# A transformer block on one core: the first feed-forward pair one group sooner in the input norm, its weights loaded third, the low-rank products first and the weight column sums moved

## The chip, the core and the metric

One NeuronCore of one Trainium2 chip runs the kernel. Its engines work side by side, each through its own list of instructions: TensorE (PE, matrix products into the PSUM banks), VectorE (DVE), ScalarE (ACT), GpSimd (POOL) and the DMA queues, here mainly that of SyncE (SP). They are kept in order by semaphores alone. The metric is the device time of one execution in microseconds.

## What is computed

The input x has 4 batches of 1024 tokens with 128 channels. It is normalised per token (xn) and goes through two branches, which are added to it.

```python
xn = layernorm(x)
# attention branch
Wm  = W_attn + (A_attn @ B_attn).reshape(384, 128)      # low-rank addition
xa  = batchnorm(xn @ Wm.T) * gamma + beta               # statistics over all 4096 tokens
q, k, v = split(xa);  y = softmax(causal(q @ k.T / sqrt(128))) @ v
y   = (y @ W_proj.T) @ (W_proj + A_proj @ B_proj).T
# feed-forward branch, weights rounded to -1, 0, 1 by their mean absolute value
h   = gelu(xn @ absmean(W_fc).T)                        # 512 wide
f   = layernorm(h) * ln_w + ln_b;  f = f @ absmean(W_pf).T
out = x + y + f
```

The statistics of the batch norm are not taken from the 4096 x 384 projections. They come from the 128 x 129 Gram matrix of xn and the combined weights, so the attention branch can start only when all tokens are normalised and that small algebra is done.

## The kernel before

Tokens are cut into 32 tiles of 128; four tiles make a group (8 groups), two a feed-forward pair (16 pairs). Everything is one hand-written order of instructions per engine, with counting semaphores between the engines. There are two parts that matter here.

**The fill, to about 36 us.** SyncE loads x in six blocks (LN_BLOCKS, four of 4 tiles and two of 8), with the feed-forward weight w_fc ahead of block 4, and then the rest of the weights. For each block VectorE takes the statistics (ln_block, L607), GpSimd raises to the power -1/2 and makes the offsets (ln_norm, L316), and ScalarE and GpSimd share the tiles to be scaled. ln_products(g) on TensorE (L824) transposes the four tiles of group g into bank 5 or 6 and adds them to the Gram matrix in bank 7. It waits for `xlo_done` at g - 1. ScalarE copies the transposed group to f16 (x_hi), VectorE takes the rest (x_low, L589). Between these lie:

- the ternary weights: ScalarE sums absolute values (weight_sum), TensorE adds them over the partitions (`thr_sum`), VectorE makes the threshold and quantises (threshold, quantise, L594 to L605), giving wq_fc and wq_pf;
- the first pairs of the feed-forward: ffn_up (two f16 products a tile, L863 and L864), gelu and g_high on ScalarE, f_stats on VectorE (L636), split_low on GpSimd (L346, `e_split` from e minus its f16 half);
- the low-rank weights: GpSimd spreads the columns of the low-rank factor into az (every third column), TensorE adds three products against it (L876) and two identity products with the plain weights (L897, L900), ScalarE copies the sum out, TensorE transposes it (L934);
- the second feed-forward weight: w_ln on GpSimd (L381), its column sums on TensorE (L927), w_centred on VectorE (L680), w_hi on ScalarE (L493), w_lo on GpSimd (L386).

**The stream, from about 35 us.** STREAM lists pairs 5 to 15, the queries and values, and the attention units. At each step TensorE does the up products of a pair and the down products of the pair five steps back (ffn_down, L904). Pair 0 goes down only when w_hi and w_lo are there. On GpSimd the batch-norm vector (nine small operations, L391 to L400) stands behind split_low(4). ScalarE scales two weights with it (L508, L509) ahead of pair 8, then folded_weights on TensorE (L945, first line L951) makes the matrices for queries and values, and VectorE finds their maxima.

An engine takes its instructions strictly in the written order. `wait_ge` stops all that stands behind it on the same engine.

## Time and profile before

| | us |
|---|---|
| median of 3 runs | 140.71 |
| lowest and highest | 140.51, 141.36 |
| profiled execution | 141.26 |
| its span, first to last instruction | 139.5 |
| TensorE busy in the span | 126.9 (91%) |
| ScalarE, GpSimd, VectorE busy | 113.2, 112.9, 107.5 |
| chain that ended last: TensorE, GpSimd, VectorE | 74%, 7%, 6% |

The span runs from the first to the last instruction; the rest of the execution's time lies around it. Times inside the trace count from the span's start. A busy share is no bound by itself: the chain of waits, followed back from the last instruction, tells which engine was waited for at each moment. A timeline row gives start, length, engine, line, operation, operands and how many instructions are merged, and in brackets how long the engine had been idle before it and for whom. Fp32 products appear as two passes each.

### The profile page before, as it was taken

The page shows a single profiled execution, that of the slowest core. Times are in us where ns is not written, and L with a number is a line of the kernel's source. Part 1 is how long each engine was busy: PE and PEld are TensorE (multiplying, and loading weights), DVE is VectorE, ACT ScalarE, POOL GpSimd, SP SyncE. Part 2 cuts the span into 40 slices and gives each one's busy share as a digit, 9 for nine tenths or more (in the row PEclk, how much of TensorE's full clock was granted, in tenths as well). Part 3 has the DMA queues.
Part 4 walks back from the last instruction along what each step waited for, and adds up shares of the span by engine and source line. Part 5 has one row for each costly group of instructions (what it writes and reads, how often), then busy time and mean ns, then how long its engine had stood idle before and what let it go on. Part 6 is the DMA issues. An engine that isn't in the chain of part 4 may idle for free.

```text
span 139.5 us, 3859 instructions
## 1 busy us (share of the span) xinstructions
PE 126.9 (91%) x1381; PEld 101.3 (73%) x1381; DVE 107.5 (77%) x366; ACT 113.2 (81%) x184; POOL 112.9 (81%) x110
## 2 busy tenths in 40 slices
PE   5759999994997899999999999999999799998990
PEld 5659866772785687777778778787778567886980
DVE  0799699919788877997998599499599686795652
ACT  4089889867999789999959998998979978999500
POOL 7388839994998999999999997698994979699400
PEclk9999999999999999999999999999999999999999
DMA  4997003099597399999999999999999999998725
GB/s 133 246 306 277 0 5 75 6 175 194 95 142 149 64 193 175 168 143 210 188 119 222 189 169 190 177 120 214 194 124 219 229 157 189 224 190 172 171 78 152
DMA packets 76418, 22.47 MB, mean 161 GB/s; under 512 B 67888, under 2 KB 76080, under 8 KB 76400
## 3 DMA queue, kind: packets, MB, share of 16 engines
q1 hardware_dynamic: 75504, 21.64, 87.2%
q10 hardware_dynamic: 896, 0.59, 1.5%
q8 instruction: 11, 0.18, 0.5%
q14 instruction: 7, 0.06, 0.1%
HBM read 3.35 MB, written 2.10 MB: 39 GB/s over the span
## 4 chain that ended last, share of the span: by engine, by line
PE 74%; POOL 7%; DVE 6%; DMA 5%; ACT 3%; issue 2%; SPq 0%; DVEq 0%; POOLq 0%; ACTq 0%
PE banks L834 6%; PE banks L991 6%; PE banks L992 5%; PE banks L993 5%; PE banks L1024 5%; PE banks L1015 5%; PE banks L1016 5%; PE banks L917 4%; PE banks L922 4%; PE banks L918 4%; PE banks L831 4%; PE banks L863 3%; PE banks L864 3%; POOL e_split L355 3%; DMA x_sb<-x_dram 2%; DMA eT<-e_split 2%
## 5 line engine op out<-in xcount | busy, mean ns | idle before, releaser
L355 POOL TENSOR_TENSOR e_split<-e,e_split 128x1024 f16<-128x1024 f32 (+1 forms) x35 | 72.3, 2078 | 8.2 <-ACT e L539 7.1
L539 ACT ACTIVATE e_split<-banks,nbias,amax 128x1024 f16<-128x1024 f32 (+7 forms) x32 | 25.4, 840 | 5.9 <-DVE nbias L755 5.9
L751 DVE TENSOR_REDUCE nmax<-banks 128x1 f32<-128x1024 f32 (+7 forms) x32 | 23.0, 752 | 9.2 <-PE banks L994 9.2
L539 ACT ACTIVATE e<-banks,nbias,amax 128x1024 f32<-128x1024 f32 (+7 forms) x32 | 25.4, 846 | 0.0
L641 DVE BATCH_NORM_STATS2 fst<-e 128x6 f32<-128x512 f32 x32 | 20.5, 681 | 2.1 <-ACT e L448 2.0
L1015 PE MATMUL banks<-u_hi,eT 128*128 128x129 f16 x144 | 19.6, 220 | 0.8 <-DMA eT<-e_split 0.5
L1016 PE MATMUL banks<-u_lo,eT 128*128 128x128 f16 x144 | 19.6, 219 | 0.0
L448 ACT ACTIVATE e<-banks 128x512 f32<-128x512 f32 x32 | 17.3, 596 | 1.3 <-PE banks L864 1.3
L917 PE MATMUL banks<-w_hi,eT 128*128 128x128 f16 x128 | 17.7, 219 | 0.0
L918 PE MATMUL banks<-w_lo,eT 128*128 128x128 f16 x128 | 17.7, 219 | 0.0
L456 ACT ACTIVATE e_split<-e 128x1024 f16<-128x1024 f32 x16 | 16.9, 1054 | 0.4
L991 PE MATMUL banks<-xT_hi,qT_hi 128*128 128x512 f16 (+3 forms) x48 | 15.6, 326 | 1.1 <-DVE qT_lo L736 1.1
L992 PE MATMUL banks<-xT_lo,qT_hi 128*128 128x512 f16 (+3 forms) x48 | 15.6, 326 | 0.0
L993 PE MATMUL banks<-xT_hi,qT_lo 128*128 128x512 f16 (+3 forms) x48 | 15.4, 326 | 0.0
L1015 PEld LDWEIGHTS banks<-u_hi,eT 128*128 128x128 f16 x144 | 14.0, 98 | 1.9 <-issue 0.6
L1016 PEld LDWEIGHTS banks<-u_lo,eT 128*128 128x128 f16 x144 | 14.1, 98 | 0.0
L917 PEld LDWEIGHTS banks<-w_hi,eT 128*128 128x128 f16 x128 | 12.5, 98 | 2.1 <-DVE x_sb L653 0.8
L863 PE MATMUL banks<-wq_fc,xT_hi 128*128 128x512 f16 x32 | 12.2, 381 | 1.9 <-ACT e L448 1.9
L1024 PE MATMUL banks<-u_hi,eT 128*128 128x129 f16 x144 | 13.4, 220 | 0.2 <-DMA eT<-e_split 0.2
L918 PEld LDWEIGHTS banks<-w_lo,eT 128*128 128x128 f16 x128 | 12.5, 98 | 1.1
L434 ACT ACTIVATE xn_ring<-x_sb,ln_nb,ln_r 128x128 f32<-128x128 f32 x21 | 8.9, 484 | 4.9 <-POOL ln_nb L323 4.8
L922 PE MATMUL banks<-w_hi,eT 128*128 128x128 f16 x128 | 12.4, 219 | 0.0
(166 smaller groups left out, 310.1 us busy)
## 6 DMA issues: line engine op xcount, KB each, us to landing
out_dram<-x_sb SPq DMA_DIRECT2D x6, 256.0 KB, 2.6
x_sb<-x_dram SPq DMA_DIRECT2D x4, 256.0 KB, 4.8
x_sb<-x_dram SPq DMA_DIRECT2D x2, 512.0 KB, 7.0
eT<-e_split SPq DMA_TRANSPOSE x64, 3.4
w_sb<-w_dram SPq DMA_DIRECT2D x1, 775.0 KB, 7.9
w_sb<-w_dram SPq DMA_DIRECT2D x1, 256.0 KB, 5.5
lora_sb<-lora_dram ACTq DMA_DIRECT2D x1, 192.0 KB, 4.6
out_dram<-x_sb ACTq DMA_DIRECT2D x1, 192.0 KB, 2.1
```

The costliest lines, as they stand in the source:

```text
L355: nc.gpsimd.tensor_tensor(e_split[:, buf, 1, 0:width(k)], e32[:, buf, 0:width(k)], e_split[:, buf, 0, 0:width(k)], ALU.subtract).then_inc( ...
L539: last = nc.scalar.activation(to[:, P * first:P * (first + i + 1)], scores_of(a, first, i + 1), ACT.Exp, bias=nbias[:, a % S_BUFS, s:s + 1 ...
L641: nc.vector.bn_stats(fst[:, n, :], e32[:, m % E_BUFS, H * t:H * (t + 1)]).then_inc(fst_done, 1)
L751: seq.mark(nc.vector.tensor_reduce(nmax[:, k % S_BUFS, s:s + 1], scores_of(k, first, i + 1), axis=AXX, op=ALU.max, negate=True))
L917: mm(to, eT[:, buf, 0, HC * t + c, :], w_hi[:, c, :], start=(c == 0), stop=False)
L918: mm(to, eT[:, buf, 0, HC * t + c, :], w_lo[:, c, :], start=False, stop=False)
L991: mm(to, qT_hi[:, query], xT_hi[:, keys], start=opens, stop=False, skip_group_check=True)
L992: mm(to, qT_hi[:, query], xT_lo[:, keys], start=False, stop=False, skip_group_check=True)
L993: mm(to, qT_lo[:, query], xT_hi[:, keys], start=False, stop=hi < end, skip_group_check=True)
L1015: mm(to, eT[:, buf, 0, first + j, :], u_hi[:, n, 0:SUM_COL], start=(j == 0), stop=False)
L1016: mm(to[:, 0:C], eT[:, buf, 0, first + j, :], u_lo[:, n, :], start=False, stop=False)
L1024: last = mm(to, eT[:, buf, 1, first + j, :], u_hi[:, n, 0:SUM_COL], start=False, stop=(j == i))
```

## The change

- SyncE loads w_fc third, ahead of x block 2 and not of block 4.
- The matrix az, its clearing and its three copies go. TensorE makes the four low-rank products right behind the warm-up, ahead of group 0, with a strided PSUM output in place of the spread factor. VectorE adds the plain weights (prep_weights) in place of TensorE's identity products and ScalarE's copies.
- threshold(0) and quantise(0) on VectorE stand ahead of ln_block(3) and not behind ln_block(4). ln_block(4) and (5) have no x_low between their parts.
- TensorE makes pair 0 (tiles 0 and 1) between groups 2 and 3, and each later pair of the fill one group sooner; pairs 0 to 4 are all made ahead of the last group. ScalarE follows: gelus and g_high one group sooner, the second weight sum behind g_high(1).
- GpSimd does split_low(0) between norm blocks 4 and 5; w_ln stands behind split_low(2), w_lo behind split_low(3), still ahead of the batch-norm vector.
- The transposes and the double projection stand ahead of pair 4 (tiles 8 and 9), in bank 4; the column sums of w_ln stand behind group 7.

The diff (declarations of tiles and semaphores left out):

```diff
--- before.py
+++ after.py
...
@@ -269,7 +267,7 @@
         @block.sync
         def _(sp):
             for k, (first, end) in enumerate(LN_BLOCKS):
-                if k == 4:
+                if k == 2:
                     sp.dma_start(w_sb[:, W_FC:W_PF], w_d[:, W_FC:W_PF]).then_inc(wfc_in, 16)
                 sp.dma_start(x_sb[:, first:end, :], x_v[:, first:end, :]).then_inc(x_in[k], 16)
             sp.dma_start(w_sb[:, W_PF:], w_d[:, W_PF:]).then_inc(w_in, 16)
@@ -310,7 +308,6 @@
             seq.mark(nc.gpsimd.memset(ident_bf[:], 0.0))
             seq.mark(nc.gpsimd.memset(mask_bf[:], 0.0))
             seq.mark(nc.gpsimd.memset(ident_h[:], 0.0))
-            seq.mark(nc.gpsimd.memset(az[:], 0.0))
             seq.mark(nc.gpsimd.memset(xs_col[:], XS))
             def ln_norm(k):
@@ -336,12 +333,7 @@
             ln_norm(3)
             seq.settle()
-            pool.wait_ge(lora_in, 16)
-            for m in range(3):
-                spread = az[:, m, :].rearrange("r (i three) -> r i three", three=3)[:, :, m]
-                nc.gpsimd.tensor_copy(spread, lora_sb[:, L_AT:L_AT + C]).then_inc(consts, 1)
             ln_norm(4)
-            ln_norm(5)
             def split_low(k):
@@ -370,20 +362,23 @@
                 nc.gpsimd.tensor_tensor(x_sb[:, bass.ds(GT * g, GT), :], x_sb[:, bass.ds(GT * g, GT), :], bias4[:],
                                         ALU.add).then_inc(badd_done, 1)
+            split_low(0)
+            ln_norm(5)
             for k in range(NK):
-                split_low(k)
+                if k > 0:
+                    split_low(k)
+                if k == 3:
+
+                    pool.wait_ge(wcentred_done, 1)
+                    pool.wait_ge(whi_done, 1)
+                    nc.gpsimd.tensor_tensor(w_lo[:], w_centred[:], w_hi[:], ALU.subtract).then_inc(wlo_done, 1)
                 if k < NF and k % 4 == 3:
                     inverse_std(k // 4)
-                if k == 0:
+                if k == 2:
                     pool.wait_ge(wq_pf_done, 1)
                     pool.wait_ge(lnw_done, 1)
                     nc.gpsimd.tensor_tensor(w_ln[:], wq_pf[:], lnw_s[:].unsqueeze(2).broadcast_to([P, HC, C]), ALU.mult).then_inc(wln_done, 1)
-                if k == 2:
-
-                    pool.wait_ge(wcentred_done, 1)
-                    pool.wait_ge(whi_done, 1)
-                    nc.gpsimd.tensor_tensor(w_lo[:], w_centred[:], w_hi[:], ALU.subtract).then_inc(wlo_done, 1)
                 if k == 4:
                     pool.wait_ge(w_in, 16)
@@ -455,52 +450,50 @@
                     act.wait_ge(eT_hi_in[(m - E_BUFS) % ET_BUFS], landed(m - E_BUFS))
                 nc.scalar.activation(e_split[:, m % E_BUFS, 0, :], e32[:, m % E_BUFS, :], ACT.Copy).then_inc(ehi_done, 1)
+            def combined_weights():
+
+                act.wait_ge(two_mm, 1)
+                nc.scalar.activation(wm[:].rearrange("p j c -> p (j c)"), banks[:, 4, 0:3 * C], ACT.Copy).then_inc(wm_done, 1)
+                nc.scalar.activation(two_proj[:], banks[:, 4, 3 * C:4 * C], ACT.Copy).then_inc(two_done, 1)
+
             ln_norm(0)
+            weight_sum(0, W_FC, wfc_in)
             ln_norm(1)
             x_hi(0)
             ln_norm(2)
             x_hi(1)
-            weight_sum(0, W_FC, wfc_in)
             ln_norm(3)
-            x_hi(2)
-            weight_sum(1, W_PF, w_in)
-            x_hi(3)
-            ln_norm(4)
             gelu(0)
             gelu(1)
-            x_hi(4)
-            ln_norm(5)
+            x_hi(2)
             g_high(0)
+            ln_norm(4)
             gelu(2)
             gelu(3)
-            x_hi(5)
-            ln_norm(6)
+            x_hi(3)
             g_high(1)
+            weight_sum(1, W_PF, w_in)
+            ln_norm(5)
             gelu(4)
             gelu(5)
+            x_hi(4)
+            g_high(2)
+            ln_norm(6)
+            gelu(6)
+            gelu(7)
+            x_hi(5)
+            g_high(3)
+            ln_norm(7)
             x_hi(6)
-            ln_norm(7)
-            g_high(2)
-            act.wait_ge(prep_mm, 2)
-            nc.scalar.activation(wmT[:], banks[:, 4, 0:3 * C], ACT.Copy).then_inc(prep_wm, 1)
-            nc.scalar.activation(woT[:], banks[:, 4, 3 * C:4 * C], ACT.Copy).then_inc(woT_done, 1)
+            combined_weights()
+            gelu(8)
+            gelu(9)
             x_hi(7)
-
             act.wait_ge(gram_done, NG)
             nc.scalar.activation(gram[:], banks[:, 7, 0:C + 1], ACT.Copy).then_inc(gram_cp, 1)
-
+            g_high(4)
             act.wait_ge(wcentred_done, 1)
             nc.scalar.activation(w_hi[:], w_centred[:], ACT.Copy).then_inc(whi_done, 1)
-            gelu(6)
-            gelu(7)
-            g_high(3)
-
-            def combined_weights():
-
-                act.wait_ge(prep_mm, 3)
-                act.wait_ge(two_mm, 1)
-                nc.scalar.activation(wm[:].rearrange("p j c -> p (j c)"), banks[:, PREP_BANK, 0:3 * C], ACT.Copy).then_inc(prep_wm, 1)
-                nc.scalar.activation(two_proj[:], banks[:, PREP_BANK, 3 * C:4 * C], ACT.Copy).then_inc(two_done, 1)
             def scaled_weights():
@@ -546,8 +539,6 @@
                 gelu(2 * k + 1)
                 g_high(k)
-            combined_weights()
-            ffn_front(4)
             for kind, k in STREAM:
                 if kind == "qu":
                     q_high(k)
@@ -653,16 +644,26 @@
                     nc.vector.scalar_tensor_tensor(x_sb[:, n, :], banks[:, back_bank(m), lo:lo + C], f_rs[:, n:n + 1], x_sb[:, n, :],
                                                    ALU.mult, ALU.add).then_inc(ffin_done, 1)
+            def prep_weights():
+
+                dve.wait_ge(prep_mm, 1)
+                nc.vector.tensor_tensor(wmT[:], banks[:, 4, 0:3 * C], w_sb[:, W_QKVT:W_QKVT + 3 * C], ALU.add)
+                nc.vector.tensor_tensor(woT[:], banks[:, 4, 3 * C:4 * C], w_sb[:, W_OT:W_OT + C], ALU.add).then_inc(prep_wm, 1)
+
             ln_block(0)
             ln_block(1)
             ln_block(2)
-            ln_block(3)
-            x_low(0)
-            ln_block(4, (1,))
             threshold(0)
             quantise(0, w_sb[:, W_FC:W_FC + H], wq_fc[:]).then_inc(wq_fc_done, 1)
+            x_low(0)
+            ln_block(3)
+            x_low(1)
+            ln_block(4)
+            f_stats(0)
             x_low(2)
-            ln_block(5, (3,))
+            ln_block(5)
+            f_stats(1)
+            x_low(3)
             dve.wait_ge(w_in, 16)
             seq.link(nc.vector.tensor_reduce(lnw_abs[:, 0:1], lnw_c, axis=AXX, op=ALU.max,
                                              apply_absolute_value=True))
@@ -670,23 +671,23 @@
             nc.vector.tensor_scalar(lnw_diag[:], ident[:], lnw_abs[:, 0:1], None, ALU.mult).then_inc(lnw_spread, 1)
             threshold(1)
             quantise(1, w_sb[:, W_PF:W_PF + H], wq_pf[:].rearrange("p k c -> p (k c)")).then_inc(wq_pf_done, 1)
+            prep_weights()
+            f_stats(2)
+            lnw_scales()
             x_low(4)
-            f_stats(0)
-            lnw_scales()
+            f_stats(3)
             x_low(5)
-            f_stats(1)
             x_low(6)
+            f_stats(4)
+            x_low(7)
             dve.wait_ge(wsum_done, 1)
             nc.vector.scalar_tensor_tensor(w_centred[:], banks[:, 2, 0:C].unsqueeze(1).broadcast_to([P, HC, C]), -1.0 / H, w_ln[:],
                                            ALU.mult, ALU.add).then_inc(wcentred_done, 1)
-            f_stats(2)
-            x_low(7)
-            f_stats(3)
             def norm_sums():
                 dve.wait_ge(bn_z, 1)
-                dve.wait_ge(prep_wm, 2)
+                dve.wait_ge(wm_done, 1)
                 zb = banks[:, 4, 0:3 * (C + 1)].rearrange("p (j c) -> p j c", j=3)
                 for j in range(3):
                     nc.vector.tensor_tensor_reduce(out=bn_prod[:, j, :], in0=zb[:, j, 0:C], in1=wm[:, j, :],
@@ -785,7 +786,6 @@
                 elif k >= 0:
                     ffn_finish(k)
-            f_stats(4)
             norm_sums()
             lows = None
             for kind, k in STREAM:
@@ -868,38 +868,40 @@
                 mm(banks[:, 0, 0:P], ident[:], ident[:], start=True, stop=True)
             pe.wait_ge(consts, 3)
+            pe.wait_ge(lora_in, 16)
+            for m in range(3):
+                to = banks[:, 4, 0:3 * C].rearrange("p (i three) -> p i three", three=3)[:, :, m]
+                mm(to, lora_sb[:, L_B + C * m:L_B + C * (m + 1)], lora_sb[:, L_AT:L_AT + C], start=True, stop=True)
+            mm(banks[:, 4, 3 * C:4 * C], lora_sb[:, L_PB:L_PB + C], lora_sb[:, L_PAT:L_PAT + C], start=True, stop=True).then_inc(prep_mm, 1)
+
             ln_products(0)
+            pe.wait_ge(wabs_done, 1)
+            mm(banks[:, 3, 0:1], ones[:], wabs[:, 0:1], start=True, stop=True).then_inc(thr_sum, 1)
             ln_products(1)
             ln_products(2)
-
-            def lora_product(m):
-                mm(banks[:, 4, 0:3 * C], lora_sb[:, L_B + C * m:L_B + C * (m + 1)], az[:, m, :], start=(m == 0), stop=False)
-
-            pe.wait_ge(wabs_done, 1)
-            mm(banks[:, 3, 0:1], ones[:], wabs[:, 0:1], start=True, stop=True).then_inc(thr_sum, 1)
-            ln_products(3)
-            pe.wait_ge(lora_in, 16)
-            pe.wait_ge(consts, 6)
-            lora_product(0)
             pe.wait_ge(wq_fc_done, 1)
             ffn_up(0, 1)
+            ln_products(3)
+            ffn_up(2, 3)
+            ln_products(4)
             pe.wait_ge(wabs_done, 2)
             mm(banks[:, 3, 0:1], ones[:], wabs[:, 1:2], start=True, stop=True).then_inc(thr_sum, 1)
-            ln_products(4)
-            lora_product(1)
-            ffn_up(2, 3)
+            ffn_up(4, 5)
+            ln_products(5)
             pe.wait_ge(lnw_spread, 1)
             mm(banks[:, 2, 0:P], ones[:], lnw_diag[:], start=True, stop=True).then_inc(lnw_all, 1)
-            ln_products(5)
-            lora_product(2)
-            ffn_up(4, 5)
-            pe.wait_ge(w_in, 16)
-            mm(banks[:, 4, 0:3 * C], ident[:], w_sb[:, W_QKVT:W_QKVT + 3 * C], start=False, stop=True).then_inc(prep_mm, 1)
+            ffn_up(6, 7)
             ln_products(6)
-            mm(banks[:, 4, 3 * C:4 * C], lora_sb[:, L_PB:L_PB + C], lora_sb[:, L_PAT:L_PAT + C], start=True, stop=False)
-            mm(banks[:, 4, 3 * C:4 * C], ident[:], w_sb[:, W_OT:W_OT + C], start=False, stop=True).then_inc(prep_mm, 1)
-            ffn_up(6, 7)
+            pe.wait_ge(prep_wm, 1)
+            for j in range(3):
+                nc.tensor.transpose(banks[:, 4, tokens(j)], wmT[:, tokens(j)], ident[:])
+            mm(banks[:, 4, 3 * C:4 * C], w_sb[:, W_O:W_O + C], woT[:], start=True, stop=True).then_inc(two_mm, 1)
+            ffn_up(8, 9)
             ln_products(7)
+            pe.wait_ge(wln_done, 1)
+            for c in range(HC):
+                last = mm(banks[:, 2, 0:C], ones[:], w_ln[:, c, :], start=(c == 0), stop=(c == HC - 1))
+            last.then_inc(wsum_done, 1)
             def ffn_down(m):
@@ -922,21 +924,7 @@
                         last = mm(to, eT[:, buf, 1, HC * t + c, :], w_hi[:, c, :], start=False, stop=(c == HC - 1))
                 last.then_inc(used_done, 1)
-            pe.wait_ge(wln_done, 1)
-            for c in range(HC):
-                last = mm(banks[:, 2, 0:C], ones[:], w_ln[:, c, :], start=(c == 0), stop=(c == HC - 1))
-            last.then_inc(wsum_done, 1)
-
-            ffn_up(8, 9)
-            pe.wait_ge(prep_wm, 1)
-            pe.wait_ge(xlo_done, NG)
-            for j in range(3):
-                last = nc.tensor.transpose(banks[:, PREP_BANK, tokens(j)], wmT[:, tokens(j)], ident[:])
-            last.then_inc(prep_mm, 1)
-
-            pe.wait_ge(woT_done, 1)
-            mm(banks[:, PREP_BANK, 3 * C:4 * C], w_sb[:, W_O:W_O + C], woT[:], start=True, stop=True).then_inc(two_mm, 1)
-
+            pe.wait_ge(two_done, 1)
             pe.wait_ge(gram_cp, 1)
             for j in range(3):
                 last = mm(banks[:, 4, (C + 1) * j:(C + 1) * (j + 1)], wmT[:, C * j:C * (j + 1)], gram[:], start=True, stop=True)
@@ -1050,7 +1038,7 @@
                         folded_weights()
                 elif kind == "att":
                     if k == 0:
-                        pe.wait_ge(consts, 9)
+                        pe.wait_ge(consts, 6)
                     scores(k)
                     back(NF + k - AHEAD)
                 else:
```

## Rows read from the trace of the kernel before

**Rows 1.** Windows: stretch, then busy us (instructions) by engine, clock, DMA

```profile
48.80:109.40 60.60, 60.59 (x734) 46.99 (x735) 50.15 (x145) 55.00 (x84) 54.96 (x37) 1.00 1.10 178
```

**Rows 2.** Chain of waits, 30 to 50 us: start, us, piece

```profile
30.40 0.91 PE banks L927 x8
```

**Rows 3.** Timeline of TensorE's first 16 us: start, length, engine, line, operation [idle before]

```profile
1.58 4.63 PE L868 MATMUL banks<-ident 128*128 128x128 f32 x20 [1.58 <-POOL ident L306]
8.43 1.09 PE L831 MATMUL banks<-ident,xn_ring 128*128 128x128 f32 x4 [2.21 <-ACT xn_ring L434]
...
11.88 1.93 PE L834 MATMUL banks<-xn_ring 128*128 128x129 f32 x8
...
14.35 1.06 PE L834 MATMUL banks<-xn_ring 128*128 128x129 f32 x8
```

**Rows 4.** Timeline of TensorE, 22 to 46 us

```profile
22.09 0.60 PE L831 MATMUL banks<-ident,xn_ring 128*128 128x128 f32 x4
...
23.52 0.91 PE L876 MATMUL banks<-az,lora_sb 64*128 64x384 f32 x2
24.36 0.39 PE L863 MATMUL banks<-wq_fc,xT_hi 128*128 128x512 f16 x1
...
25.23 0.81 PE L897 MATMUL banks<-w_sb,ident 128*128 128x384 f32 x2
...
33.22 0.39 PE L863 MATMUL banks<-wq_fc,xT_hi 128*128 128x512 f16 x1 [1.94 <-ACT e L448]
...
34.15 0.52 PE L934 MATMUL banks<-ident,wmT 128*128 128x128 f32 x3
...
34.73 0.83 PE L942 MATMUL banks<-gram,wmT 128*128 128x129 f32 x6
...
45.22 0.49 PE L951 MATMUL banks<-ident 128*128 128x128 f32 x2 [0.83 <-ACT wv_scaled L509]
```

**Rows 5.** Timeline of VectorE, 7 to 28 us

```profile
7.52 0.47 DVE L614 BATCH_NORM_STATS2 ln_st<-x_sb 128x6 f32<-128x128 f32 x2
...
8.99 0.48 DVE L614 BATCH_NORM_STATS2 ln_st<-x_sb 128x6 f32<-128x128 f32 x2
...
15.56 0.23 DVE L598 TENSOR_SCALAR thr<-banks 128x1 f32<-128x1 f32 x2 [1.22 <-PE banks L879]
...
16.34 0.75 DVE L605 SCALAR_TENSOR_TENSOR wq_fc<-w_sb,thr,below 128x512 f16<-128x512 f32 x1
...
17.61 0.48 DVE L614 BATCH_NORM_STATS2 ln_st<-x_sb 128x6 f32<-128x128 f32 x2
...
20.58 0.15 DVE L667 TENSOR_REDUCE lnw_abs<-w_sb 128x1 f32<-128x4 f32 x1
...
23.01 1.28 DVE L641 BATCH_NORM_STATS2 fst<-e 128x6 f32<-128x512 f32 x2
...
27.60 0.66 DVE L591 TENSOR_TENSOR xT_lo<-banks,xT_hi 128x512 f16<-128x512 f32 x1
```

**Rows 6.** Timeline of ScalarE, its first normalisation

```profile
7.07 1.26 ACT L434 ACTIVATE xn_ring<-x_sb,ln_nb,ln_r 128x128 f32<-128x128 f32 x3 [4.26 <-POOL ln_nb L323]
```

**Rows 7.** Timeline of GpSimd, 16 to 37 us

```profile
16.47 1.81 POOL L330 TENSOR_SCALAR xn_ring<-x_sb,ln_r,ln_nb 128x128 f32<-128x128 f32 x3
20.68 1.64 POOL L321 TENSOR_TENSOR ln_r<-ln_arg,neg_half 128x8 f32<-128x8 f32 x1 [2.40 <-DVE ln_arg L621]
...
22.70 1.75 POOL L330 TENSOR_SCALAR xn_ring<-x_sb,ln_r,ln_nb 128x128 f32<-128x128 f32 x4
24.42 2.13 POOL L355 TENSOR_TENSOR e_split<-e,e_split 128x1024 f16<-128x1024 f32 x1
26.51 1.04 POOL L381 TENSOR_TENSOR w_ln<-wq_pf,lnw_s 128x512 f32<-128x512 f16 x1
...
32.82 1.16 POOL L386 TENSOR_TENSOR w_lo<-w_centred,w_hi 128x512 f16<-128x512 f32 x1 [1.09 <-ACT w_hi L493]
...
36.92 0.27 POOL L362 TENSOR_SCALAR f_arg<-f_mv 128x8 f32<-128x8 f32 x1
```

6 lines of the change are left out of this document (2 added, 4 removed).

## The prediction

> **What bounds the kernel now.** I read the windows by stage first. From 48.8 to 109.4 us TensorE is busy for 60.59 of 60.60 us [rows 1], so that stage only slides: it ends as much sooner or later as it starts. I then followed the chain of waits back from 48.8 us, where the change can act. The end waits for the folded weights, TensorE's L951, which start at 45.22 us [rows 4]; they wait for the batch-norm vector of GpSimd. GpSimd comes to that through one unbroken run: inverse deviations from 36.92 us [rows 7], a residual half, the nine small operations, and two scalings on ScalarE. From 36.92 to 45.22 us that is 8.30 us. Ahead of it lies a relay over four engines: TensorE's column sums of the feed-forward weights (30.40 to 31.31), [rows 2], VectorE's centring, ScalarE's w_hi, GpSimd's w_lo at 32.82, for which GpSimd had been idle 1.09 us [rows 7]. After w_lo (it ends at 33.98) GpSimd had 2.94 us more to go to 36.92, a wait for pair 3 and its residual half; in the new order pair 3 is done ahead of w_lo. So one number decides the change: when w_lo ends. In the old kernel its counterpart is 36.92 us; in the new one the 8.30 us follow w_lo directly.
>
> **What fed the relay before.** TensorE. From 8.43 us it never stops until 31.3 us. Its first products run at half pace: the 20 warm-up passes take 4.63 us, 0.23 each, and eight passes at 11.88 us still take 1.93, while the same eight at 14.35 us take 1.06 [rows 3]. These are the 1.2 and the 2.4 GHz level, although the column of the granted clock shows 1.00 in this stretch too. It was low throughout a warm-up of 4.63 us, stood idle for 2.21 us, and rose after some 5.5 us without a pause.
>
> **The change, part by part.**
>
> Low-rank products. Three products against the spread matrix go (23.52 to 24.36 us, 0.84 each [rows 4]), and so does the identity product of 0.81 at 25.23 and a narrower one, together about 3.7 us of TensorE. The four narrow products that stay are moved between the warm-up and group 0. The warm-up ends at 6.21 us and group 0 can't start before 8.33 us, when the normalised tiles of ScalarE are there (7.07 plus 1.26 [rows 6]). Eight passes at 0.23 take 1.85 us and end at 8.06: they cost nothing. If their strided output doubled them, group 0 would start 1.6 us late. I take nothing, as the plain product is the nearest row. GpSimd's clearing of az and its three copies fall into idle time of GpSimd: nothing.
>
> The additions that TensorE did through the identity are now VectorE's (prep_weights): 384 and 128 columns from PSUM. The x_low row has 512 columns in 0.66 us [rows 5]; by width 0.5 and 0.2, so 0.7 us, between 0.5 and 1.0.
>
> The w_fc load, now third on SP's queue. In front of x block 2 it puts 256 KB. In the old trace block 2 was there when VectorE came to it at 7.52 us [rows 5]. I estimate it 0.8 us later than before, about 7.7 us, hence VectorE 0.2 late there. This is covered, because VectorE then has to wait for the threshold anyway (below). Blocks 4 and 5 and w_pf keep their places. The first weight sum on ScalarE lies between normalisations 0 and 1 and ends by 9.0 us: nothing.
>
> VectorE's new order is what costs. threshold(0) and quantise(0) stand ahead of ln_block(3). They need a sum that TensorE makes after group 0. With a full clock group 0 takes 1.43 us (22.09 to 23.52 [rows 4]), so the sum is there at 8.43 + 1.43 + 0.3 = 10.2 us. VectorE is idle from about 9.2 us, where before it started block 3 at 8.99 us. Queued behind the wait are block 3, and for that GpSimd's and ScalarE's normalisation 3 and TensorE's group 3. From 10.2 us VectorE has no pause until x_low(4), which TensorE's group 6 waits for. I price this row of work by one the trace has: from threshold(0) at 15.56 us to the end of x_low(6) at 28.2 us, VectorE had 12.6 us without a pause [rows 5]. It holds both quantisations, five x_lows, one block of 8, two f_stats, the layer-norm scales. The new list, threshold(0) to x_low(4), is the same with five x_lows too, and on top: ln_block(3), 1.47 us (7.52 to 8.99); ln_block(4), 2.4 us (17.61 to 20.58 less an x_low); a third f_stats, 1.4 us (1.28 at 23.01 us and its two short aggregates); prep_weights, 0.7 us; and about 0.3 us in which f_stats(0) waits for the second gelu (an estimate; none if ScalarE is quicker, 1 us if late). Sum: 10.2 + 12.6 + 1.47 + 2.4 + 1.4 + 0.7 + 0.3 = 29.1 us.
>
> TensorE then, in order: group 6, 1.43; transposes and projection, 0.58 (34.15 to 34.73); pair 8/9, 0.87 (24.36 to 25.23); group 7, 1.43 [rows 4]; the column sums, moved behind it, 0.91 [rows 2]. 29.1 + 5.2 = 34.3 us. From the sums' end to the start of w_lo it was 31.31 to 32.82, 1.5 us; w_lo takes 1.16 [rows 7]. w_lo ends at 37.0 us, and 8.3 us later L951 starts: 45.3 to 45.4 us against 45.22 us. TensorE itself comes out alike, by my estimate: its first down product follows w_lo as before, with the same four pairs up to L951. The six passes for the batch-norm sums (L942, 34.73 us [rows 4]) lie in the wait for w_lo.
>
> So the 3.7 us taken from TensorE turn into waits: for normalisation 3, for block 4, for the second weight sum, and for x_low(4). The sum is +0.2 us: span 139.7, and with what lies around it (141.26 against a span of 139.5 us) 141.5 us. The profiled execution is 0.55 us above the median of 140.71. One to one this would be 140.9 us. Some of the 0.55 may be its late rise of the clock, which the new order need not share; I take 141.1 us.
>
> **GpSimd and VectorE side by side.** While quantise(0) ran its L605 (16.34 us, 0.75 us, both inputs in SBUF [rows 5]) three tiles of GpSimd at 16.47 us took 1.81 us, while four took 1.75 at 22.70 us [rows 7]. quantise(1) now falls on GpSimd's last norm block. I charge 0.5 us; GpSimd is idle before w_lo for four times as long, so nothing reaches the end. The Trainium skill (GPSIMD Engine Reference, Key points) says that GpSimd shares its SBUF interfaces with VectorE and that they contend when a VectorE instruction has two SBUF inputs; by that rule the sum is unchanged, and the room in the second rival shrinks by 0.5 us. The trace agrees (1.81 us for three tiles).
>
> **Rivals.**
>
> Forecast: the clock is up before group 0 or within it, and VectorE paces the fill. TensorE now works from 1.58 to 8.06 us, longer than the 5.5 us after which it rose before. Own range 140.3 to 141.9. Chance 0.54.
>
> The clock is still low through group 0 (slower). Place: TensorE's group 0, which the threshold and thereby all of VectorE's list hang on. Price: 12 passes at 0.22 against 0.12, so 2.6 less 1.4, 1.2 us, which nothing absorbs. It decides where group 0's eight L834 passes take 1.9 us and not 1.06. For it: 4.63 us of warm-up did not raise it. Against: 1.85 us more. Time 142.3. Chance 0.20.
>
> GpSimd becomes the bound (faster). From its norm tiles of block 4, about 20.7 us, it has split 0, 2.1; block 5, 3.74 (20.68 to 24.42); splits 1 and 2, 4.2; w_ln, 1.0; split 3, 2.1 [rows 7]: 33.9 us, against 35.8 for w_lo's start in my sum. If the relay over VectorE and TensorE is that much quicker (ScalarE's gelus never wait, an x_low less ahead of group 6), 1.9 us are won: 139.2. Against: each term is a row without idle time. Chance 0.14.
>
> TensorE's work was the bound and all of its 3.7 us come off: 137.2. For it: no pause from 8.43 to 31.3 us. Against: the list above. Chance 0.06.
>
> The clock falls back in the fill (slower). TensorE would have waits of 1.5 to 2.4 us between 14 and 29 us. Group 6 to the sums would take 5.2 us more: up to 146. Against: in the old trace it stood idle for 1.94 us ahead of 33.22 us and came back at full pace [rows 4]. Chance 0.06. The Trainium skill (TensorE: Matmul & The Clock Gate, Part 1) says that the throttled state is the default and activity lifts it, and that idle time brings it back: by that the waits are a risk, the fuller start a gain. The trace agrees with the first half (0.23 us a pass, then 0.13).
>
> **How the numbers follow.** A measurement of this kernel tells about 1% from no change: 139.3 and 142.1 us. Faster: the case of 137.2 and two thirds of the 139.2 case, 0.15. Slower: two thirds of the 142.3 case and the fall of the clock, with a little for a dearer prep_weights, 0.21. The rest, 0.64, is no change. Range 139.2 to 142.8: the two middle cases with the bounds of prep_weights and of the gelu's wait.
>
> **What would show it.** threshold(0) at 10.2 us with VectorE idle for about a microsecond ahead of it; ln_block(3)'s result at 13.7 and not 10.4 us; VectorE then full to 29 us; TensorE's group 6 waiting for x_low at 29 us; w_lo at 35.9 us after 2 us of idle GpSimd; L951's counterpart at 45.4 us; from there the same 94 us. Wrong if group 6 starts before 28 us, if GpSimd is never idle ahead of w_lo, if group 0's passes take 0.22 us, or if the stage after 49 us changes its length.

## The result, and the profile after

The changed kernel took 144.33 us in the median (143.73 to 145.18, 4 runs) against 140.61 us for the kernel before in the same sessions. The ratio is 1.027, with a 95% interval of 1.022 to 1.033. The forecast was no change, 141.1 us, with a range that ended at 142.8. It is slower by 3.7 us. In what follows, an execution more than 1.5% above the fastest of its kernel counts as slow (one each of e1_filler, e9_all_repairs and e10_lowrank_filled); it stands in the medians and ranges, but not in the ratios.

| | before | after |
|---|---|---|
| median, us | 140.61 | 144.33 |
| profiled execution, us | 141.26 | 143.94 |
| its span, us | 139.5 | 142.2 |
| TensorE busy in the span, us | 126.9 | 124.2 |
| first folded product (L951, now L939) starts at | 45.22 | 48.08 |
| span left from there | 94.3 | 94.1 |

So what comes behind the folded weights is as long as it was, and the whole difference arises ahead of them. The timeline of TensorE has the stations of the fill, in the columns of [rows 3]:

```profile
7.28 0.38 PE L875 MATMUL banks<-lora_sb 64*128 64x128 f32 x2
8.41 0.66 PE L831 MATMUL banks<-ident,xn_ring 128*128 128x128 f32 x4 [0.75 <-ACT xn_ring L429]
...
9.80 0.28 PE L879 MATMUL banks<-wabs,ones 128*128 128x1 f32 x2
...
30.29 0.63 PE L831 MATMUL banks<-ident,xn_ring 128*128 128x128 f32 x4 [3.08 <-DVE xT_lo L582]
30.75 1.86 PE L834 MATMUL banks<-xn_ring 128*128 128x129 f32 x8
...
36.04 1.06 PE L903 MATMUL banks<-w_ln,ones 128*128 128x128 f32 x8
...
48.08 0.49 PE L939 MATMUL banks<-ident 128*128 128x128 f32 x2
```

Group 0 runs at full rate: it starts at 8.41 us and the sum behind it at 9.80, where [rows 3] had passes at half rate up to 13.8 us. The low-rank products are done at 7.66 us, ahead of it, and cost nothing. The sum for the threshold is there at 9.80 + 0.28 us. TensorE then waits 3.08 us for x_low(4), until 30.29 us; the forecast had this wait, ending at 29.1 us. What it did not have in its sum: the eight passes that follow take 1.86 us again. The windows of the same stretch show it by the granted clock (the column after GpSimd's):

```profile
27.00:30.30 3.30, 0.21 (x2) 0.05 (x1) 3.20 (x13) 3.30 (x7) 3.30 (x3) 1.00 0.00 0
30.30:34.70 4.40, 4.40 (x21) 3.65 (x22) 2.42 (x6) 1.69 (x5) 4.02 (x3) 0.61 1.00 189
34.70:40.00 5.30, 4.09 (x31) 3.18 (x29) 4.26 (x15) 4.58 (x9) 1.36 (x2) 1.00 0.75 141
```

0.61 from 30.3 to 34.7 us, and 1.00 behind it. At the low level lie the rest of group 6, the transposes and the first products of pair 4. VectorE's timeline has the other surprise:

```profile
10.12 0.22 DVE L589 TENSOR_SCALAR thr<-banks 128x1 f32<-128x1 f32 x2 [1.13 <-PE banks L879]
...
13.49 0.17 DVE L612 TENSOR_SCALAR ln_arg<-ln_mv 128x4 f32<-128x4 f32 x1
...
21.20 1.20 DVE L612 TENSOR_SCALAR ln_arg<-ln_mv 128x8 f32<-128x8 f32 x1
...
29.46 0.68 DVE L582 TENSOR_TENSOR xT_lo<-banks,xT_hi 128x512 f16<-128x512 f32 x1
```

The threshold starts at 10.12 us after 1.13 us of idle VectorE, block 3's ln_arg at 13.49. One instruction is much longer than it was priced: ln_arg of block 5 (L612), 128 x 8 elements, takes 1.20 us at 21.20 us, where ln_arg of block 4, of the same size, took 0.17 us in the same execution. GpSimd's timeline lies beside it:

```profile
20.23 2.14 POOL L347 TENSOR_TENSOR e_split<-e,e_split 128x1024 f16<-128x1024 f32 x1
...
38.64 1.16 POOL L374 TENSOR_TENSOR w_lo<-w_centred,w_hi 128x512 f16<-128x512 f32 x1 [4.32 <-ACT w_hi L496]
39.77 0.26 POOL L354 TENSOR_SCALAR f_arg<-f_mv 128x8 f32<-128x8 f32 x1
```

split_low(0) runs from 20.23 to 22.37 us, and L612 ends at 22.40. w_lo starts at 38.64 us after GpSimd has been idle for 4.32 us; the forecast had 35.9 and 2. From its end to L939 it is 8.3 us, as from 36.92 to 45.22 us before.

### The profile page after: what moved, and what is told of

Read it like the earlier page. It is cut to its first block, busy times and chain, and to the rows that moved or that the text cites. A ratio compares the mean times of both kernels' runs of the same rounds, so it can differ in the third digit from the quotient of the medians.

```text
span 142.2 us, 3846 instructions
## 1 busy us (share of the span) xinstructions
PE 124.2 (87%) x1377; PEld 99.2 (70%) x1377; DVE 109.6 (77%) x368; ACT 112.2 (79%) x182; POOL 112.1 (79%) x106
## 4 chain that ended last, share of the span: by engine, by line
PE 60%; DVE 21%; POOL 6%; DMA 6%; ACT 2%; issue 2%; DVEq 0%; POOLq 0%; ACTq 0%
PE banks L979 5%; PE banks L981 5%; PE banks L980 5%; PE banks L1003 5%; PE banks L1012 5%; PE banks L1004 5%; DVE fst L632 4%; PE banks L919 4%; PE banks L920 4%; PE banks L924 4%; DMA eT<-e_split 3%; DVE ln_st L605 3%; DVE xT_lo L582 3%; DMA x_sb<-x_dram 2%; PE banks L863 2%; PE banks L864 2%
## 5 line engine op out<-in xcount | busy, mean ns | idle before, releaser
L919 PE MATMUL banks<-w_hi,eT 128*128 128x128 f16 x128 | 17.7, 219 | 1.1 <-POOL w_lo L374 1.1
L318 POOL TENSOR_TENSOR ln_r<-ln_arg,neg_half 128x4 f32<-128x4 f32 (+1 forms) x6 | 7.3, 1222 | 6.7 <-DVE ln_arg L612 5.3
```

What stands on the lines that cost most here:

```text
L919: mm(to, eT[:, buf, 0, HC * t + c, :], w_hi[:, c, :], start=(c == 0), stop=False)
```

## The experiments

Two theories were set against each other. In the first, the relay over VectorE's list is as forecast, and two things lie on top of it: the hold of ln_arg (1.0 us) and the fall of the clock (about 1.4 us). In the second they lie in slack and the new order has another cost. All ratios are against the kernel before on the same chip. The chips differ between the groups of experiments: the kernel before had medians of 140.61 us beside the changed kernel, 139.96 us beside e1_filler to e4_lowrank_alone, and 140.6 us beside the others. So a difference between medians of two groups is sure to some 0.7 us only, and the stations inside the traces carry the argument.

**The clock held up ahead of group 6.**

```diff
             ffn_up(6, 7)
+            pe.wait_ge(wq_pf_done, 1)
+            for _ in range(12):
+                mm(banks[:, 3, P:2 * P], ident[:], ident[:], start=True, stop=True)
             ln_products(6)
```

> The changed kernel with 12 filler products into unused columns of bank 3, in TensorE's wait ahead of group 6 (27.2 to 30.3 us). Theory A (the wait of 3.1 us makes the clock fall, and group 6 to the column sums run partly at half rate, 6.7 instead of 5.2 us): granted clock 1.00 throughout, group 6 to the end of the column sums in about 5.2 us, 1.3 to 1.5 us off the end, near 142.9 us. Theory B (the low clock falls into slack, VectorE's list alone sets the end): within 0.3 us of the changed kernel.

143.09 us (142.16 to 144.58), ratio 1.018 (1.009 to 1.026): 1.2 us below the changed kernel in the medians, 1.4 us by the ratios. TensorE's timeline of this run:

```profile
26.88 2.84 PE L896 MATMUL banks<-ident 128*128 128x128 f32 x24
30.12 0.63 PE L831 MATMUL banks<-ident,xn_ring 128*128 128x128 f32 x4 [0.40 <-ACT xn_ring L429]
30.58 1.06 PE L834 MATMUL banks<-xn_ring 128*128 128x129 f32 x8
...
34.22 1.06 PE L906 MATMUL banks<-w_ln,ones 128*128 128x128 f32 x8
```

From 30.12 to the end of the column sums at 35.1 us it is 5.0 us; the changed kernel took 6.65. So in the profiles the low clock cost 1.7 us. w_lo came 1.75 us sooner, at 36.89, and the span was 140.4 against 142.2 us. The first theory holds for this part. The four executions lie in two pairs: two near 142.2 us with a mean granted clock of 1.000 and 0.996, and two near 144.3 us with 0.974 and 0.972. So the clock still fell in two of them, at a place that the profile of the first doesn't show.

**split_low(0) behind norm block 5.**

```diff
-            split_low(0)
             ln_norm(5)
+            split_low(0)
```

> The changed kernel with GpSimd's split_low(0) behind norm block 5, as before. Theory A (VectorE's ln_arg of block 5 took 1.20 us, not 0.17, because GpSimd's residual half ran beside it): ln_arg takes 0.17 to 0.2 us, x_low(4) ends 1.0 us sooner, and the end comes 1.0 us sooner, more if the clock then stays up. Theory B (the long ln_arg is chance or has another cause): it stays at 1.2 us or shows up elsewhere, and the end stays within 0.3 us.

143.09 us (142.56 to 144.67), ratio 1.023 (1.015 to 1.032), 1.2 us below the changed kernel in the medians, but only 0.5 us by the ratios, whose intervals overlap. The trace decides. VectorE's timeline has ln_arg of block 5 back at its usual length:

```profile
17.86 0.17 DVE L612 TENSOR_SCALAR ln_arg<-ln_mv 128x8 f32<-128x8 f32 x1
...
22.46 0.17 DVE L612 TENSOR_SCALAR ln_arg<-ln_mv 128x8 f32<-128x8 f32 x1
```

That is what the first theory said. From the start of the threshold to the end of x_low(4) VectorE took 18.99 us, against 20.02 in the changed kernel. The whole list was late in this profile, and the windows of TensorE's first microseconds show why:

```profile
8.00:9.00 1.00, 0.71 (x4) 0.71 (x5) 0.71 (x6) 1.00 (x4) 0.81 (x3) 0.59 1.20 289
...
10.00:11.00 1.00, 1.00 (x8) 1.00 (x7) 0.00 (x0) 0.94 (x4) 0.82 (x3) 0.50 1.28 349
...
12.00:14.00 2.00, 1.25 (x12) 1.09 (x11) 1.96 (x7) 0.60 (x1) 0.00 (x0) 1.00 0.28 115
```

```profile
1.58 4.01 PE L868 MATMUL banks<-ident 128*128 128x128 f32 x20 [1.58 <-POOL ident L304]
...
8.29 1.11 PE L831 MATMUL banks<-ident,xn_ring 128*128 128x128 f32 x4 [1.62 <-ACT xn_ring L429]
9.20 1.93 PE L834 MATMUL banks<-xn_ring 128*128 128x129 f32 x8
...
30.51 0.63 PE L831 MATMUL banks<-ident,xn_ring 128*128 128x128 f32 x4 [2.38 <-DVE xT_lo L582]
30.98 1.06 PE L834 MATMUL banks<-xn_ring 128*128 128x129 f32 x8
```

Here the clock had already risen in the warm-up (20 passes in 4.01 us, not 4.64), TensorE stood idle for 1.62 us ahead of group 0, and group 0 ran at 0.50. The threshold came 1.3 us late. The wait of 2.38 us ahead of group 6, on the other hand, did not bring the clock down: the passes at 30.98 us are at full rate.

**Both edits together.**

> The filler products and split_low(0) behind norm block 5 together. Theory A: both gains add, 2.3 to 2.5 us off the changed kernel, near 141.9 us, 0.9% above the kernel before, and close to the forecast of 141.1. Theory B (a further wait takes over, for instance w_ln or the batch-norm sums): less than 1.5 us.

141.70 us (141.15 to 142.46), ratio 1.010 (1.004 to 1.017). The two parts add: 2.6 us below the changed kernel (2.4 by the ratios). Its profiled execution, the slowest of its four, again had the low group 0 (idle 1.44 us ahead of it). The two executions near 142.3 us had a mean granted clock of 0.988, the two near 141.2 us 1.00.

**The wait ahead of group 0 filled too.** e3_both with five more products behind the low-rank ones:

```diff
+            for _ in range(5):
+                mm(banks[:, 0, 0:P], ident[:], ident[:], start=True, stop=True)
             ln_products(0)
```

> The kernel with both repairs (e3_both) and five more filler products behind the low-rank ones, in TensorE's wait ahead of group 0. Theory A (in part of the executions the clock rises in the warm-up and falls again in the wait of 1.4 us ahead of group 0, which then runs at half rate and makes the first threshold 1.3 us late): group 0 at full rate, granted clock 1.00, the executions near 141.2 become the rule and those near 142.3 go: median 0.5 us or more below e3_both. Theory B (that low stretch costs nothing, or the fillers only delay group 0): no difference or slower.

141.47 us, and five executions within 0.42 us (141.25 to 141.67); ratio 1.007 (1.005 to 1.010). The executions near 142.3 us are gone, as the first theory wanted; the median came down by only 0.2 us, not 0.5, because the fillers also delay group 0 a little where the clock is up (it starts at 8.76 us). This is the new order without its accidents, and GpSimd's timeline can be held against the forecast's sum:

```profile
33.55 2.13 POOL L347 TENSOR_TENSOR e_split<-e,e_split 128x1024 f16<-128x1024 f32 x1
36.42 1.15 POOL L374 TENSOR_TENSOR w_lo<-w_centred,w_hi 128x512 f16<-128x512 f32 x1 [0.74 <-ACT w_hi L496]
37.55 0.26 POOL L354 TENSOR_SCALAR f_arg<-f_mv 128x8 f32<-128x8 f32 x1
```

w_lo starts at 36.4 us (forecast 35.9). 0.2 of the 0.5 us stand already at the threshold (10.40 us against 10.2); the rest are hand-overs, the one from the fillers to group 6 among them.

**Block 3 ahead of the threshold** (on e1_filler):

```diff
+            ln_block(3)
             threshold(0)
             quantise(0, w_sb[:, W_FC:W_FC + H], wq_fc[:]).then_inc(wq_fc_done, 1)
             x_low(0)
-            ln_block(3)
```

> The changed kernel with the filler products of e1_filler, and ln_block(3) ahead of threshold(0) on VectorE again. Theory A (VectorE's list from the threshold to x_low(4) paces the fill, and its idle 1.1 us ahead of the threshold is lost): block 3 fills that idle time, x_low(4) ends 1.2 us sooner, 1.1 to 1.3 us off e1_filler. Theory B (ScalarE's gelus or GpSimd pace it): less than 0.4 us off.

142.01 us (141.23 to 143.28), ratio 1.013 (1.006 to 1.019): 1.1 us below e1_filler in the medians. But the intervals of the two overlap, and in the profiled executions w_lo came only 0.47 us sooner (36.42 against 36.89). VectorE's timeline shows why that pair is no clean test:

```profile
8.02 0.48 DVE L605 BATCH_NORM_STATS2 ln_st<-x_sb 128x6 f32<-128x128 f32 x2 [0.84 <-DMA x_sb<-x_dram]
...
9.50 0.48 DVE L605 BATCH_NORM_STATS2 ln_st<-x_sb 128x6 f32<-128x128 f32 x2
...
10.98 0.22 DVE L589 TENSOR_SCALAR thr<-banks 128x1 f32<-128x1 f32 x2
```

In this execution block 2 of x came late: VectorE waited 0.84 us for it, and in the changed kernel's profile it started at 7.40 us. ln_arg of block 5 was held again, for 1.27 us, until GpSimd's split_low(0) ended. Counted from the threshold, the list was shorter by just what was taken out: 18.51 us against 20.00 in e1_filler, with block 3's statistics at 1.48.

**f_stats(2) behind x_low(4)** (on e1_filler):

```diff
-            f_stats(2)
             lnw_scales()
             x_low(4)
+            f_stats(2)
```

> The changed kernel with the filler products of e1_filler, and f_stats(2) behind x_low(4) on VectorE. Theory A (VectorE's list sets the start of group 6): group 6 starts up to 1.4 us sooner, w_lo and the end 1.2 to 1.4 us sooner than in e1_filler. Theory B (group 6 would next wait for its normalised tiles at about 29.5 us, or the sums for another step): at most 0.7 us.

141.61 us (141.53 to 142.91), ratio 1.011 (1.006 to 1.016), 1.5 us below e1_filler. In the profile x_low(4) ended at 29.95 us and group 6 could start only at 30.92:

```profile
28.24 2.84 PE L896 MATMUL banks<-ident 128*128 128x128 f32 x24
30.92 0.60 PE L831 MATMUL banks<-ident,xn_ring 128*128 128x128 f32 x4
```

The fillers, which end there, held it up. So the length of VectorE's list does count, but how much of the 1.4 us can be had was cut short by the experiment itself. This profile also shows group 0 at half rate without any pause ahead of it: TensorE had worked since 1.58 us, and the clock had not risen yet.

```profile
9.17 1.93 PE L834 MATMUL banks<-xn_ring 128*128 128x129 f32 x8
```

The profiles taken together show how rigid the list is:

| profile | threshold starts, us | x_low(4) ends | between them | what is out of the list |
|---|---|---|---|---|
| changed kernel | 10.12 | 30.14 | 20.02 | |
| e1_filler | 9.97 | 29.97 | 20.00 | |
| e2_split_behind | 11.38 | 30.37 | 18.99 | the hold, 1.03 |
| e3_both | 11.16 | 30.16 | 19.00 | the hold |
| e5_gap_filled | 10.40 | 29.39 | 18.99 | the hold |
| e6_block3_first | 10.98 | 29.49 | 18.51 | block 3, 1.48 |
| e7_fstats_behind | 11.34 | 29.95 | 18.61 | one f_stats, 1.40 |
| e9_all_repairs (below) | 12.33 | 28.74 | 16.41 | all three |

Each edit alone shortens the way to x_low(4) by what its instructions take, within 0.02 us; the three together come within 0.3 us of their sum.

**The low-rank part alone, on the kernel before.** The products go ahead of group 0, az with its copies, the identity products and ScalarE's copies go, and prep_weights stands behind x_low(6):

```diff
+            for m in range(3):
+                to = banks[:, 4, 0:3 * C].rearrange("p (i three) -> p i three", three=3)[:, :, m]
+                mm(to, lora_sb[:, L_B + C * m:L_B + C * (m + 1)], lora_sb[:, L_AT:L_AT + C], start=True, stop=True)
             ln_products(0)
...
-            lora_product(0)
...
-            nc.scalar.activation(wmT[:], banks[:, 4, 0:3 * C], ACT.Copy).then_inc(prep_wm, 1)
...
             x_low(6)
+            prep_weights()
```

> The kernel before with only the low-rank part of the change: products ahead of group 0, the sums with the plain weights on VectorE behind x_low(6), no spread matrix, nothing else moved. Theory A (in the old order TensorE's queue from 8.4 to 31.3 us paces the relay to w_lo): 1.0 to 1.9 us faster than the kernel before, bounded by the 1.1 and 0.8 us that GpSimd stands idle before and after w_lo. Theory B (TensorE's 3.7 us were never on the path): within 0.3 us of the kernel before.

138.37 us (138.09 to 138.68), ratio 0.986 (0.981 to 0.991): 1.4% faster than the kernel before, and faster than anything in the new order. Timeline of TensorE and then of GpSimd:

```profile
25.90 0.66 PE L829 MATMUL banks<-ident,xn_ring 128*128 128x128 f32 x4 [0.64 <-ACT xn_ring L428]
26.39 1.06 PE L832 MATMUL banks<-xn_ring 128*128 128x129 f32 x8
27.29 1.06 PE L918 MATMUL banks<-w_ln,ones 128*128 128x128 f32 x8
...
42.26 0.49 PE L942 MATMUL banks<-ident 128*128 128x128 f32 x2 [0.81 <-ACT wv_scaled L500]
```

```profile
30.02 1.16 POOL L380 TENSOR_TENSOR w_lo<-w_centred,w_hi 128x512 f16<-128x512 f32 x1
31.88 2.13 POOL L349 TENSOR_TENSOR e_split<-e,e_split 128x1024 f16<-128x1024 f32 x1 [0.70 <-ACT e_split L450]
33.98 0.26 POOL L356 TENSOR_SCALAR f_arg<-f_mv 128x8 f32<-128x8 f32 x1
```

The column sums start at 27.29 us and not at 30.2 to 30.4 [rows 2], and w_lo follows GpSimd's queue with no idle time (1.09 us in [rows 7]). Of these 2.9 us, 1.3 are not the saved work: in this profile groups 0 and 1 ran at full rate, in that of [rows 3] at half rate (next experiment). The other 1.6 us reach the end, up to the point where GpSimd is the bound.

**Is that gain the clock?** The kernel before with a longer warm-up:

```diff
-WARM_UP = 10
+WARM_UP = 14
```

> The kernel before with 14 warm-up products, so that TensorE is busy up to about 8 us as with the low-rank products there, and nothing else. Theory A (part of the gain of e4_lowrank_alone, and of the 0.5 us by which the profiled execution of before lies above its median, is the earlier clock): 0.3 to 0.9 us faster than the kernel before, and the other 1 us of e4_lowrank_alone's gain is the TensorE work saved. Theory B (the clock in groups 0 and 1 lies in slack): within 0.2 us of before.

140.55 us (139.89 to 141.72, 10 runs), ratio 1.000 (0.996 to 1.004). The second theory, by the times. In the profile the clock rose within the warm-up, which so ended at 6.5 and not at about 8 us. Groups 0 and 1 ran at full rate and the column sums started at 28.92, 1.3 us sooner, yet the median did not move. So a longer warm-up alone doesn't give e4_lowrank_alone's gain; against this profile its column sums are still 1.63 us sooner. That this is TensorE's saved work and not the two copies that ScalarE saves in the same edit was not tested apart. The comparison has a flaw: the profile had a fall of its own, after an idle 1.93 us, and the products behind it ran at half rate:

```profile
31.91 0.51 PE L863 MATMUL banks<-wq_fc,xT_hi 128*128 128x512 f16 x1 [1.93 <-ACT e L448]
32.21 0.63 PE L864 MATMUL banks<-wq_fc,xT_lo 128*128 128x512 f16 x1
32.63 0.63 PE L863 MATMUL banks<-wq_fc,xT_hi 128*128 128x512 f16 x1
...
44.92 0.49 PE L951 MATMUL banks<-ident 128*128 128x128 f32 x2 [0.28 <-ACT wv_scaled L509]
```

The inverse deviations started at 35.60 us, 1.32 sooner than before, but L951 at 44.92, only 0.30 sooner. TensorE gave the double projection late, ScalarE's copies, gelus and scalings queued behind it, and they ate 1.0 us. Still, where the clock was high in both kernels the times agree too: the executions whose mean granted clock reads 0.995 or more took 140.3 us on average here (5 of them) and 140.2 us in the kernel before (8).

**The same with the five fillers of e5_gap_filled ahead of group 0** (on e4_lowrank_alone):

> e4_lowrank_alone with five filler products behind the low-rank ones, ahead of group 0. Theory A (its executions differ by how the clock stands in group 0): less scatter and up to 0.3 us less than e4_lowrank_alone, about 138.2 us, as the old order doesn't hang a threshold on group 0. Theory B (there the clock of group 0 paces the fill as in the changed kernel): 0.5 us or more faster.

138.52 us (138.21 to 140.45), ratio 0.983 (0.977 to 0.989): no difference that these runs can show. So in the order of e4_lowrank_alone, where TensorE has waits in the fill, the fillers ahead of group 0 gain nothing. This profile had a fall further on: the wait of 1.93 us ahead of pair 4 is the same as in e4_lowrank_alone, pair 4 itself ran at full rate, and then the transposes took 0.84 us and not 0.51:

```profile
31.30 0.84 PE L927 MATMUL banks<-ident,wmT 128*128 128x128 f32 x3
```

**The load alone** (on e4_lowrank_alone):

```diff
-                if k == 4:
+                if k == 2:
                     sp.dma_start(w_sb[:, W_FC:W_PF], w_d[:, W_FC:W_PF]).then_inc(wfc_in, 16)
```

> e4_lowrank_alone with w_fc loaded third as in the change, and nothing else. Theory A (the earlier load delays x blocks 2 and 3 by under a microsecond and is hidden): within 0.3 us of e4_lowrank_alone. Theory B (block 2 or 3 comes late and VectorE waits in the fill): 0.5 us slower or more, with VectorE waiting on the load ahead of block 2.

139.10 us (138.68 to 139.83), ratio 0.990 (0.986 to 0.994), 0.7 us above e4_lowrank_alone; the intervals overlap, and the comparison is inconclusive. VectorE waited 0.22 us for block 2, and L942 started 0.3 us later (42.59). The 0.3 us can't be put down to the load: group 0 of this profile also ran at half rate, after 1.40 us of idle TensorE. Up to there the two together cost 0.3 us. The profiled execution lost 1.3 us more behind L942 (95.3 us are left of its span, against 94.0 in e4_lowrank_alone), which I have not explained.

**All repairs of the new order**: e5_gap_filled with the edits of e6 and e7 and a shorter filler:

```diff
-            for _ in range(12):
+            for _ in range(7):
```

> The changed order with every repair at once: both stretches of filler products (seven ahead of group 6 in place of twelve, so that they can't hold it up), split_low(0) behind norm block 5, ln_block(3) ahead of the threshold, f_stats(2) behind x_low(4). Theory A (VectorE's list and the two clock stretches are all that the change costs; then GpSimd, idle 0.7 us ahead of w_lo in e5_gap_filled, is next): 1.2 us from block 3 and 0.7 us from GpSimd's idle time, 1.9 us below e5_gap_filled, near 139.6 us, somewhat below the kernel before but above e4_lowrank_alone. Theory B (something else in the new order costs too): no more than 0.9 us below e5_gap_filled.

141.07 us (140.15 to 142.85, 10 runs), ratio 1.003 (0.997 to 1.008). Five executions lie between 140.15 and 140.35, five between 141.78 and 142.85. The profile is of the second kind (142.10 us): the clock had not risen when the fillers came, they took 2.50 us and not 1.38, and group 0 and the threshold were late:

```profile
8.15 2.50 PE L877 MATMUL banks<-ident 128*128 128x128 f32 x10
...
12.02 0.28 PE L881 MATMUL banks<-wabs,ones 128*128 128x1 f32 x2
...
34.08 1.16 PE L908 MATMUL banks<-w_ln,ones 128*128 128x128 f32 x8 [0.30 <-POOL w_ln L381]
```

The upper five I put down to this from the one profile; four of them read a mean granted clock of 1.00 like it, the fifth 0.972, which is something else. The lower five are 1.2 us below e5_gap_filled, between the two theories. The last line shows what stops the gain: with VectorE's list short, TensorE's column sums wait for w_ln, that is for GpSimd, whose list is the next bound.

**w_lo behind pair 3 in the best kernel.** On e4_lowrank_alone, with GpSimd's split_low(3) ahead of w_lo, and on ScalarE:

```diff
+            gelu(6)
+            gelu(7)
+            g_high(3)
             act.wait_ge(wcentred_done, 1)
             nc.scalar.activation(w_hi[:], w_centred[:], ACT.Copy).then_inc(whi_done, 1)
-            gelu(6)
-            gelu(7)
-            g_high(3)
```

> e4_lowrank_alone with one more part of the change: ScalarE does pair 3 ahead of w_hi, and GpSimd does split_low(3) ahead of w_lo. Theory A (the end follows from when GpSimd has done both w_lo and split_low(3), and it was idle 0.70 us between them): no idle time there, the inverse deviations start 0.6 to 0.7 us sooner than at 33.98 us, about 137.7 us. Theory B (with w_lo later, the down products of pair 0 start later and TensorE sets the folded weights): L951's counterpart within 0.2 us of e4_lowrank_alone's 42.26 us.

138.42 us (138.13 to 139.23), ratio 0.985 (0.979 to 0.990): no gain. The idle time between the two is gone and the inverse deviations start at 33.67 us, 0.3 sooner, but L942 starts at 42.52:

```profile
31.62 0.52 PE L925 MATMUL banks<-ident,wmT 128*128 128x128 f32 x3 [1.80 <-DVE xT_lo L582]
...
42.52 0.49 PE L942 MATMUL banks<-ident 128*128 128x128 f32 x2 [0.47 <-ACT wv_scaled L500]
```

TensorE waits 1.80 us for an x_low ahead of the transposes, ScalarE's combined copies and gelus stand behind these, and the scalings of the weights come behind pair 7 on ScalarE. A new wait took the place of the old one.

## Why the prediction was wrong

The relay and its bound held. One number decides, the end of w_lo; 8.3 us follow it, in every profile of the new order; the rest of the kernel keeps its length (94.1 against 94.3 us). The low-rank products were free (done at 7.66 us, group 0 at 8.41), and the load was hidden (VectorE came to block 2 at 7.40 us, 7.52 before). The threshold was forecast for 10.2 us and came at 10.12, block 3's ln_arg for 13.7 and ended at 13.66.

The sum for x_low(4), 29.1 us, was 1.0 us short. The missing term is one instruction, ln_arg of block 5, 1.20 us and not 0.17. The failed step is the paragraph on GpSimd and VectorE side by side. It charged 0.5 us for quantise(1) beside GpSimd's tiles (0.8 in the trace, 2.55 us against 1.75 for four, and in slack), and looked at one direction only: VectorE holds GpSimd's tiles up. The order had also put a 2.1 us residual half of GpSimd across VectorE's ln_arg, and there the hold went the other way. e2_split_behind took the 1.03 us out of VectorE's list by moving that one GpSimd instruction, and e3_both and e5_gap_filled repeat it. Without the hold the sum is right: 30.14 less 1.03 is 29.1 us. A little luck is in that: the 0.3 us for f_stats(0)'s wait did not come, and the other rows were 0.4 us longer in all, half of it ln_block(4) (2.60 us and not 2.4).

The step from group 6 to the column sums, 5.2 us, was 6.65 us. Its missing term is the clock. The forecast had it as its last rival, "the clock falls back in the fill", with a chance of 0.06 and a time of up to 146 us. The sum itself took nothing for it. It came about, over 4.4 of the 6.65 us, and cost 1.7 us in the profiles (6.65 against 4.99 in e1_filler; the forecast's 5.2 was 0.2 too long for the full clock). The evidence held against it, one idle stretch of 1.94 us without harm, was too thin: the same stretch in e10_lowrank_filled and e11_before_warm had a fall behind it, and the forecast itself expected waits of up to 2.4 us, where the real one was 3.08. The hold made the wait longer, so the two misses may not be independent; in e2_split_behind's one profile, with 2.38 us, there was no fall.

Together: 0.1 us that the sum itself had (45.3 against 45.22), 1.0 hold, 1.45 for the step from group 6 to the column sums, and 0.35 of hand-overs in the relay give the 2.9 us between 45.22 and 48.08. The other microsecond of the 3.7 us between the medians lies in how the executions scatter. The profiled one of before was 0.65 us above its median and that of after 0.4 below. Group 0 at half rate was seen in the profiles of e2_split_behind, e3_both and e7_fstats_behind, not in that of the changed kernel. Whether it makes the executions above 144.7 us stays open: all four have the same mean granted clock, 0.988. I had it as the rival of 0.20 with 1.2 us; e2 shows 1.3 at the threshold, e7 1.2. Its cause was half right: in e7 the clock had not yet risen, as the rival says, although TensorE had worked without a pause from 1.58 to past 10.9 us, longer than the 8.06 us that the forecast set against it; in e2 and e3 it had risen and fallen again.

Where the forecast said that the 3.7 us taken from TensorE turn into waits, it was right for this order, and e4_lowrank_alone shows what that hid. In the old order the same saving is worth 1.4% (0.9 to 1.9), some 2 us. The rival "TensorE's work was the bound" was true of the part for about half of its 3.7 us, and the moves around it gave it back: e5_gap_filled, the new order with its accidents removed, is 3.1 us above e4_lowrank_alone. At x_low(4) block 3's place is worth 1.48 us and the third f_stats 1.40; how much of that reaches the end is not settled, as GpSimd's list comes next (e9_all_repairs). The medians of e6 and e7 lie 1.1 and 1.5 us below e1_filler's, with the flaws named above and on another chip.

## What to carry to other kernels

Try each part of a bundled change alone: here one of them was a gain of 1.4% and the others turned it into a loss of 2.7%. When an engine is relieved of work by making others earlier in its queue wait, write down its new idle stretches as costs, not as slack, since it may come back from them at half rate. When an instruction of GpSimd is moved, look at which short instructions of VectorE it will now lie across.

## What was unexpected about the hardware

- A VectorE operation on 128 x 8 fp32 elements in SBUF waited until GpSimd's residual half (two SBUF inputs, 2.1 us) had ended: 1.20, 1.18, 1.18 and 1.27 us in the profiles of the changed kernel, e1, e7 and e6, each ending within 0.03 us of that half's end, against 0.17 us in e2, e3 and e5 without the overlap. The Trainium skill (GPSIMD Engine Reference, Key points) names the shared SBUF interfaces; the trace agrees that the two engines hold each other up, and here the short VectorE instruction paid. Not every short one does: four operations on 128 x 1 (lnw_scales) took 0.57 us together at 28.96 us in the changed kernel, beside such a half.
- The length of one idle stretch does not tell whether TensorE is soon at half rate behind it. The same wait of 1.93 or 1.94 us ahead of pair 4 had no fall behind it in the kernel before [rows 4], e4 and e8, one at once in e11, and one 0.9 us later in e10. Ahead of group 0 there was a fall with 1.40, 1.44 and 1.62 us (e8, e3, e2) and none with 1.69 us (e11); ahead of group 6 one with 3.08 us (the changed kernel) and none with 2.38 us (e2). The Trainium skill (TensorE: Matmul & The Clock Gate, Part 1) says that idle time brings the throttle back; the trace agrees, with 0.50 granted in group 0 of e2.
- Before its first change in an execution the granted clock reads 1.00 even where 20 passes take 4.64 us; only the durations show the low level there.
